# Cross-attention and a two-expert feed-forward layer: the output banks are emptied in mid-stage, and GpSimd makes the first part of the projection weights

**Profile.** How to read it: one execution, slowest core, us unless ns; L and a number is a source line. 1 busy time by engine, 2 the same in 40 slices (tenths; PEclk the granted TensorE clock), 3 DMA queues, 4 the chain that set the end, 5 groups by cost and what they waited for, 6 DMA issues and landing times. The chain is left out here.

```text
span 1659.0 us, 25131 instructions
## 1 busy us (share of the span) xinstructions
PE 1544.4 (93%) x8340; PEld 931.6 (56%) x8340; DVE 1019.5 (61%) x1887; ACT 961.1 (58%) x1816; POOL 411.5 (25%) x753
## 2 busy tenths in 40 slices
PE   5999999999999999999968999999999999999997
PEld 2333333333333333333326877888888888888885
DVE  7899999999999999999823233333332323333322
ACT  2788888888888888888852232333333333333332
POOL 4254444444544444444230001010000101010100
PEclk9999999999999999999988999999999999999999
DMA  4445545546556565565326758666676666666640
GB/s 148 149 156 174 182 143 187 178 140 212 168 200 206 162 212 184 166 212 171 108 77 245 293 193 290 207 211 208 184 235 188 206 213 208 210 209 184 215 142 26
DMA packets 156942, 306.92 MB, mean 185 GB/s; under 512 B 12240, under 2 KB 49104, under 8 KB 156048
## 3 DMA queue, kind: packets, MB, share of 16 engines
q1 hardware_dynamic: 151536, 288.21, 54.1%
q0 software_dynamic: 5280, 17.11, 2.6%
HBM read 202.18 MB, written 50.92 MB: 153 GB/s over the span
## 5 line engine op out<-in xcount | busy, mean ns | idle before, releaser
L1144 DVE TENSOR_REDUCE maxes<-v_bank 128x1 f32<-128x512 f32 x1024 | 647.0, 679 | 48.2 <-PE v_bank L880 45.8
L702 ACT ACTIVATE probs<-a_bank 128x512 f32<-128x512 f32 x1024 | 550.2, 612 | 123.8 <-PE a_bank L893 122.8
L880 PE MATMUL v_bank<-kst,qst 64*128 64x512 f32 x1024 | 406.3, 478 | 13.6 <-DMA qst<-pad_row 8.9
L893 PE MATMUL a_bank<-qst,kst 64*128 64x512 f32 x1024 | 396.8, 463 | 9.7 <-ACT probs L702 9.4
L893 PEld LDWEIGHTS a_bank<-qst,kst 64*128 64x128 f32 x1024 | 169.2, 184 | 311.6 <-ACT probs L702 210.2
L907 PE MATMUL o_bank<-probs,vt 128*32 128x512 f32 x2048 | 273.6, 605 | 51.3 <-ACT o_sb L786 50.7
L814 ACT ACTIVATE half_h<-v_bank 128x512 f32<-128x512 f32 x132 | 79.2, 600 | 380.0 <-PE v_bank L1035 333.8
L1294 DVE TENSOR_TENSOR leaky<-v_bank,half_h 128x512 f32<-128x512 f32 x132 | 91.3, 692 | 335.4 <-ACT half_h L814 335.4
L1056 PE MATMUL a_bank<-w_buf,act_t 128*128 128x512 f32 x864 | 223.4, 397 | 0.0
L679 POOL DMA_INDIRECT out<-rows_in x33 | 34.7, 1051 | 748.0 <-DVE rows_in L1318 742.6
L1035 PE MATMUL v_bank<-f_even,w_buf 128*128 128x512 f32 x768 | 189.3, 396 | 0.0
(11 more groups left out here) (122 smaller groups left out, 1480.7 us busy)
## 6 DMA issues: line engine op xcount, KB each, us to landing
w_buf<-up_t SPq DMA_DIRECT2D x120, 512.0 KB, 4.2
w_buf<-down_t SPq DMA_DIRECT2D x120, 512.0 KB, 4.2
kst<-kparts SPq DMA_DIRECT2D x96, 256.0 KB, 5.1
qst<-qparts SPq DMA_DIRECT2D x96, 256.0 KB
up_t<-w_parts SPq DMA_DIRECT2D x32, 512.0 KB, 2.9
down_t<-w_parts SPq DMA_DIRECT2D x32, 512.0 KB, 4.4
w_buf<-up_t SPq DMA_DIRECT2D x6, 2048.0 KB, 11.4
w_buf<-down_t SPq DMA_DIRECT2D x6, 2048.0 KB, 10.3
```

What stands on the lines that cost most here:

```text
L702: nc.scalar.activation(probs[:, q % 4, j, :], a_slot(it, s, j)[0][:, :], ACT.Exp, scale=SCALE).then_inc(a_read, 1)
L880: nc.tensor.matmul(bank[:, :], qst[top:top + HALF, slot, hp, c * P:(c + 1) * P], kst[top:top + HALF, slot, hp, :], start=True, stop=True). ...
L893: nc.tensor.matmul(bank[:, :], kst[top:top + HALF, slot, hp, c * P:(c + 1) * P], qst[top:top + HALF, slot, hp, :], start=True, stop=True). ...
L1144: nc.vector.reduce_max(maxes[:, score_slot(r, s), n:n + 1], v_slot(it, s, j)[0][:, :], AX.X).then_inc(v_read, 1)
```

**Starting point.**

| what | value |
|---|---|
| time, median of 3 runs | 1663.0 us (1661.28 to 1663.4) |
| the profiled execution: its time, its span | 1660.73 us, 1659.0 us |
| TensorE busy | 1544.4 us (93%) |
| VectorE busy | 1019.5 us (61%) |
| ScalarE busy | 961.1 us (58%) |
| GpSimd busy | 411.5 us (25%) |
| mean granted clock of TensorE | 0.992 of full speed |

**Task.**

```python
# x, ctx: (32, 128, 512) f32; w_router (2, 512); w_fc (2, 2048, 512); w_proj (2, 512, 2048)
def xattn(q, k, v):                       # 8 heads over the 128 rows of d, 16 rows each
    qk = einsum('bdm,bdn->bmn', qh, kh) / sqrt(16)
    return einsum('bmn,bcn->bcm', softmax(qk, -1), vh)

def ffn(x):                               # top 1 of 2 experts
    p = softmax(x_flat @ w_router.T, -1)
    h = einsum('nd,ehd->enh', x_flat, w_fc)
    a = square(where(h >= 0, h, 0.5 * h))
    y = einsum('enh,edh->end', a, w_proj)
    return einsum('end,en->nd', y, onehot(argmax(p)) * max(p))

x = x + xattn(layernorm(x), ctx, ctx)
x = x + ffn(layernorm(x))
```

**Change tried.** Three things are edited. ScalarE's copy out of the o_bank stood ahead of slot 4 and of slot 0 of the next step; it now stands between the second and the third exponential of slots 3 and 7. ScalarE's `round_weights`, once in slot 2 and once in slot 5, is gone. GpSimd makes the same first part with a `tensor_copy` just ahead of its subtraction in `split_weights`, once the raw weights are in SBUF.

```diff
             def split_weights(it, w):
+                pool.wait_ge(a_read, a_through(it, 2 * w + 1, MORE))
+                wait(pool, w_stored[w], 16 * it)
+                pool.tensor_copy(w_parts[w][:, HI, :, :], w_raw[w][:, :, :]).then_inc(w_rounded[w], 1)
                 pool.wait_ge(w_rounded[w], it + 1)
-                wait(pool, w_stored[w], 16 * it)
                 pool.tensor_tensor(w_parts[w][:, LO, :, :], w_raw[w][:, :, :], w_parts[w][:, HI, :, :].bitcast(F32),
                                    ALU.subtract).then_inc(w_split[w], 1)
...
-            def exps(it, s):
+            def exps(it, s, heads):
...
-                for j in range(GH):
+                for j in heads:
...
                 for s in range(NQ):
-                    if s == 0 and has(it - 1):
-                        o_evac(it - 1, 1)
-                    if s == 4 and has(it):
-                        o_evac(it, 0)
-                    exps(it, s)
+                    exps(it, s, range(GH // 2))
+                    if s % NCH == NCH - 1 and has(it):
+                        o_evac(it, s // NCH)
+                    exps(it, s, range(GH // 2, GH))
...
-                    if (s == 2 or s == 5) and has(it):
-                        round_weights(it, {2: 1, 5: 3}[s])
...
-            def round_weights(it, s):
-                w = s // 2
-                sc.wait_ge(a_read, a_through(it, s, MORE))
-                wait(sc, w_stored[w], 16 * it)
-                nc.scalar.activation(w_parts[w][:, HI, :, :], w_raw[w][:, :, :], ACT.Copy).then_inc(w_rounded[w], 1)
```

**Effect.** Run time went down by 1.7%.

| what | before | after |
|---|---|---|
| time, median of 5 runs | 1662.79 us (1661.28 to 1663.4) | 1633.82 us (1631.93 to 1635.22) |
| ratio to before | | 0.9825 (95% interval 0.9812 to 0.9838) |
| the profiled execution: time, span | 1660.73, 1659.0 us | 1635.22, 1633.5 us |
| one step of the first stage, between 250 and 700 us | 25.46 us | 24.57 us |

The changed kernel is 29 us faster. The step is 0.885 us shorter, which makes 28.3 us in 32 steps, so the gain lies in the steps themselves. The last of the 32 transpositions of the maxima, one a step, shows it in the two profiled executions: it starts at 825.49 us in the old kernel and at 798.50 in the new one, 27.0 us earlier.

What follows compares the result with a forecast made beforehand. VectorE was taken as nearest to bounding the first stage. Its idle time was to shrink by 0.41 us and about half of the other 1.0, some 0.85 us a step, 27 us in 32 steps: 1663 - 27 = 1636 us, range 1621 to 1655.

Steps and rivals of the forecast that it cites:

- The copy out of the o_bank stands on the path: First stage: TensorE waits for ScalarE's o_bank copy 24 times in 300 us, 19.8 us in all; VectorE then runs dry.
- In mid-slot the copy falls into ScalarE's wait for scores: Slots 3 and 7: the copy fills time ScalarE would wait for scores, so the next group's product no longer waits.
- Taking two rounds off ScalarE pays for the copies' new place: ScalarE, slots 3 and 7: dropping two rounds of 655 ns, 1.3 us a step, makes up for the copies' place.
- GpSimd has room for the work: GpSimd takes two copies of 1.3 us, 2.6 us a step; it idles over 10 us a step waiting for ScalarE's rounding.
- VectorE comes nearest to bounding the kernel: First stage: VectorE idles only 17.0 us of 300 ahead of its maxima, about 1.44 us of a 25.4 us step.
- The sum, in which VectorE's idle time shrinks by its gap of 0.41 us and by half of the other 1.0: First stage: VectorE's idle time gives back some 0.85 us a step, 27 us in 32 steps.
- The 0.41 us gap: VectorE runs dry for 0.41 us after the product's 1.08 us wait for the o_bank; counted on in full.
- The 46 us: Upper limit of the gain: all of VectorE's idle time given back, 32 x 1.44 us.
- The way to the other side: GpSimd's added copies slow VectorE's reads or delay key and query parts, 0.4 us a step: about 1676 us; slower 0.07.

**Why the prediction came out right, and which of its steps did not hold.**

The prediction said 1636 us, and the kernel took 1633.82, 29 us less than before. The main cause of those 29 us is that the single o_bank is now emptied in the middle of slots 3 and 7, so that TensorE's next product no longer waits for it. With this move alone, the rounding of the weights left on ScalarE, the kernel took 1635.75 us: 26.5 of the 29 us.

- **The copy out of the o_bank stands on the path: held.** The product waited for it 50.7 us in all, and none of that is left. The two places pay separately. Moving only the copy that stood ahead of slot 4 saved 13.9 us, where TensorE had waited 1.08 us a step; moving the one ahead of slot 0 too saved 12.6 more, where it had waited 0.57. About half of the 50.7 us came through, and VectorE is what held back the other half: with half of the input of VectorE's maxima left out in both kernels, the same change took the time from 1652.88 to 1601.77 us, 51 us. (That is for the whole change; how much of the 51 us the moved rounding gives was not measured apart.)
- **In mid-slot the copy falls into ScalarE's wait for scores: held, and one of the two copies needed it.** With both copies behind the fourth exponential of the same slots, the kernel took 1646.3 us, 12.5 us more, and the product at slot 0 waited 0.57 us again. The product at slot 4 did not wait even so: for the copy in slot 3 it was enough to stand ahead of the weight copy and the query rounding.
- **Taking two rounds off ScalarE pays for the copies' new place: did not hold.** Nothing had to be paid. ScalarE waited 43.1 us of 300 for TensorE's scores before. The rounds moved alone saved 3.5 us (1658.78 us), and ScalarE's wait for scores rose to 51.7 us. On top of the move their gain of about 2 us is not clear of the measurement: the two intervals overlap.
- **GpSimd has room for the work: held, with the cost overestimated.** The prediction took 1.3 us for GpSimd's copy, twice the 645 ns of a copy of half the size. It took 610 ns. That other copy gathers its elements with a stride, this one reads them in order. This is the likely reason why size alone was the wrong scale; no run changed the stride alone. The maxima's mean stayed (679 ns, now 677), so GpSimd's added work did not slow VectorE, and no engine that computes is seen waiting for GpSimd between 300 and 600 us. The Trainium skill's "GPSIMD Engine Reference", section "Performance versus the Vector engine", puts a body with little arithmetic at 1.03 cycles an element and the two-input `tensor_tensor` at about 2.6. At its 1.2 GHz, an estimate from that page makes 0.44 and 1.11 us for 512 elements, 0.67 us apart. The trace agrees with the difference: the copy and the subtraction took 610 and 1278 ns, 0.67 us apart, each 0.17 us longer than the estimate for its elements alone.
- **VectorE comes nearest to bounding the kernel: held for the next limit, not for what set the step.** It was read from VectorE's small idle time, 1.44 us of a 25.4 us step. With the input of the maxima halved in the old kernel, VectorE was busy for 202 us of 300 instead of 282, and the step went only from 25.46 to 25.39 us; of the 9 us that the whole kernel gained, 8 were there in the first 63 us, while the pipeline fills. So VectorE did not set the old step. By elimination it was the chain between TensorE and ScalarE, with the wait for the o_bank in it; no run made TensorE faster by itself. In the changed kernel the same cut takes the step from 24.57 to 23.74 us: there VectorE sets part of it. TensorE's waits for VectorE do not show which case one is in. They come to 4.4 us of 300 in the old kernel and 11.7 in the changed one, but to 11.0 with the copies behind the fourth exponential (a step of 24.96 us), and there is no such row with the copies moved alone (24.59 us).
- **The sum, in which VectorE's idle time shrinks by its gap of 0.41 us and by half of the other 1.0: right in total, partly by luck.** The two terms make 0.92 us, where the prediction wrote 0.85; unrounded they give 29 to 30 us and not 27. The 0.41 us gap went, but the other two shrank only from about 0.45 and 0.52 us to 0.34 and 0.45. VectorE's idle time ahead of its maxima fell by 0.65 us a step. The other 0.24 came from its busy time, which the prediction held fixed: 281.79 us in 11.8 steps are 23.9 us, 289.03 in 12.2 are 23.7, and 0.17 us of that is the maxima's (239.5 us in the 11.8 steps, now 246.1 in 12.2). The idle time gave less than the terms said and the busy time gave what no term held; that the two nearly cancelled was luck. The 46 us that the prediction set as the most were thus no hard limit, as idle time was only one of the two things that could shrink.
- **The way to the other side** (a slower VectorE, or late key and query parts, 1676 us) did not happen: the maxima kept their length, and it is GpSimd that waits for ScalarE's key parts, 15.6 us in 300, so it is not late with them.

**What to carry to other kernels.**

When a single accumulator bank is handed from one group to the next, put its copy right behind its last matmul, ahead of other work in the copying engine's list, and where that engine would wait for its producer anyway: here that was worth 26.5 us of 1663, and two exponentials later it lost 12.5 of 29. Taking work off an engine that waits for its producer 43 us in 300 buys next to nothing; look first at what it waits for. An engine with 6% idle time is not yet the bound, but it can cap what another repair gives: here 29 us came of a wait of 50.7. To tell the two apart, cut its work and measure, in the kernel before and in the changed one.

**What the runs showed that was not expected.**

- TensorE's busy time rose from 276.65 to 296.26 us in 300 while a step's matmuls stayed the same, and at 296 us it still let the step shrink by 0.84 us once half of the maxima's input was left out. The granted clock was 1.00 in all these windows. The Trainium skill, "Perfetto Trace Analysis", section "Identifying Performance Opportunities", says that matmul busy time is not a good measure of how close TensorE is to its roofline; the trace agrees, since in the same 296 us of busy time TensorE did 1898 matmuls in the changed kernel and 1961 with the lighter VectorE.
- VectorE's busy time depends on how its work follows on itself. In the changed kernel's timeline a single maximum shows 0.68 us, two in a row 1.29 and six in a row 3.66, 0.61 each:

```profile
401.39 0.68 DVE L1136 TENSOR_REDUCE maxes<-v_bank 128x1 f32<-128x512 f32 x1
...
408.08 3.66 DVE L1136 TENSOR_REDUCE maxes<-v_bank 128x1 f32<-128x512 f32 x6
```
